# One stage's split into high and low halves in another order: the low half behind the next chunk's sum, the projection one chunk later

## The chip, the cores and the metric

The kernel runs on one core of one Trainium2 chip. A core has five engines that run their own instruction streams and meet in semaphores: TensorE (PE, matrix products), VectorE (DVE), ScalarE (ACT), GpSimd (POOL) and SyncE (SP, which here only issues DMAs). The metric is the device time of one launch in microseconds (us), the median of several runs. A launch works on a batch of 8 images.

## The reference

Two layers on x of 8 x 256 x 128 x 128 in float32. Cut to what matters:

```python
# layer 0
h = relu(einsum('bchw,oc->bohw', x, pw1_w) + pw1_b)
# ... a mask of the k best of 256 channels and six offsets per image, from means of h
outs = [depthwise(h[:, :128] * mask, w_i(image)) for w_i in (3x3, 5x5, 7x7)]
out = einsum('bchw,oc->bohw', concat(outs), pw_w[:, :384]) + pw_b
y = out + x
# layer 1
x_proj = einsum('bchw,mc->bmhw', y, w_in)            # 256 -> 16 channels
f = fft2(x_proj)                                     # its magnitudes set a gain per frequency
x_enh = ifft2(f * gain).real
result = y + einsum('bmhw,cm->bchw', x_enh, w_out)
```

## The kernel before, in words

The 8 images run one after the other, and each goes through stages. Stage A makes h, stage C makes the three depthwise convolutions as matrix products and writes them to a DRAM tensor `conv_out`, stage D makes y and its projection on 16 channels, stage E starts the two-dimensional Fourier transform. What follows of layer 1 for one image is folded into the stages A and C of the next. The change lies in stage D.

Stage D goes over the image in 32 chunks of 4 image rows (512 pixels). Loops `j` over 8 groups of 4 chunks are written out four times (`s` = 0 to 3); the first group stands ahead of the loop. The text calls the chunks of one image 0 to 31. For chunk c:

- SP loads the chunk's convolutions (`load_g`, L432, 768 KB, into one of four buffers `gl`) and its piece of x (`load_x`, L291, 512 KB, into one of four buffers `xr`), and stores the finished block (`store_y`, L438, 512 KB). All three go into the same DMA queue, in the order store of c, load_g of c+4, load_x of c+4. The loads of c+4 wait for the sum of chunk c, whose buffers they take.
- ACT turns the convolutions into float16 (`convert`, L646, the high half), makes the high half of the finished block (`high_block`, L651) and adds the bias to x (`add_bias`, L657, two instructions).
- POOL subtracts the high half of the convolutions from them (L535, the low half).
- PE makes the 1x1 product (`pointwise`): 6 products of the high half, 6 with the low half of the weights, 6 of the low half of the convolutions (L1373). Between the first 6 and the second 6 stands `project` of an earlier chunk (L1385, 16 small products from the high and low half of a finished block).
- DVE adds product, bias and x into `yst` (`block_sum`, L974, two instructions, two buffers `yst`), makes the low half of the block (`low_block`, L980) and takes the projection out of PSUM (`project_out`, L984).

The order on each engine is the order in which the code is written; semaphores name the chunk. `convert` of chunk c also waits until `pointwise` of c-2 is done. `block_sum` waits until the store from the same `yst` buffer, that of c-2, has landed:

```python
dve.wait_ge(y_out[g], n * YI + j * 32 + 16 * (s // 2 + 1))
```

Stage E begins on PE at L1405, after the last `project_out`.

Of the kernel before, what the change touches and what calls it, by code (L numbers as in the profile page):

```python
# [19 lines left out]
NCH = P // ROWS  # L20
# [51 lines left out]
def build(nc, t):  # L72
    with ExitStack() as ctx:
# [3 lines left out]
        def sem(name):  # L77
            return ctx.enter_context(nc.semaphore(name))
# [156 lines left out]
        yh_done, yl_done = sem("yh_done"), sem("yl_done")  # L235
# [13 lines left out]
        CX, C2, CV, CS = XSLOTS, 2, 2, 2  # L249
# [5 lines left out]
        J4 = NCH // 4  # L255
# [287 lines left out]
        def _(act):  # L543
# [97 lines left out]
            def phase_d(n):  # L641

                def convert(j, s):
                    act.wait_ge(g_in[s], n * (16 * NCH // 4) + j * 16 + 16)
                    act.wait_ge(pw_ready, n * NCH + j * 4 + (s + 1))
                    S.copy(gh[s % 2], gl[s]).then_inc(gh_done, 1)  # L646

                def high_block(j, s):
                    act.wait_ge(x_used, n * XQ + j * 4 + (s + 1 + CX + 2 * NCH))
                    act.wait_ge(xp_ready, n * NCH + j * 4 + (s + 1))  # L650
                    S.copy(y_hl[0][s % 2], yst[s % 2]).then_inc(yh_done, 1)  # L651

                def add_bias(j, s):
                    act.wait_ge(x_in[s], n * XI + j * 16 + (2 * XI1 + 16))
                    act.sem_inc(passed["act"], 1)
                    for h in range(KH):
                        S.activation(xr[s][:, h, :], xr[s][:, h, :], ACT.Identity,  # L657
                                     bias=k["pwb"][:, h:h + 1]).then_inc(xb_done, 1)

                act.wait_ge(g_early, n * 16 + 16)  # L660
                act.sem_inc(passed["act"], 1)
                for s in range(2):
                    convert(0, s)
                    add_bias(0, s)
                for s in range(2, 4):
                    convert(0, s)
                    high_block(0, s - 2)
                    add_bias(0, s)
                with act.Fori(1, J4) as j:
                    for s in range(4):  # L670
                        convert(j, s)
                        high_block(j + (s - 2) // 4, (s - 2) % 4)
                        add_bias(j, s)
                for s in range(2, 4):
                    high_block(J4 - 1, s)

# [28 lines left out]
            phase_b(0)  # L705
            phase_c(0)
            phase_d(0)
            phase_e1(0)
            with act.Fori(1, B) as n:
                high_input(n, 0, 0)  # L710
                high_input(n, 0, 1)
                magnitudes(n - 1)
                phase_a(n)
                for g in range(4):
                    columns_back(n - 1, g)
                phase_b(n)
                rows_back(n - 1)
                phase_c(n)
                phase_d(n)
                phase_e1(n)  # L720
# [7 lines left out]
        def _(dve):  # L728
# [2 lines left out]
            dve.sem_inc(lo_done, C2)  # L731
            dve.sem_inc(t_ready, CV)
            dve.sem_inc(xp_out, C2)
            dve.sem_inc(v_low, 1)
            V.memset(ones[:, :], 1.0).then_inc(setup, 1)
            V.memset(ones16[:, :], 1.0).then_inc(setup, 1)
# [229 lines left out]
            def phase_d(n):  # L966

                def block_sum(j, s):
                    g = s % 2
                    dve.wait_ge(pw_ready, n * NCH + j * 4 + (s + 1 + C2))  # L970
                    dve.wait_ge(xb_done, n * (KH * NCH) + j * 8 + KH * (s + 1))
                    dve.wait_ge(y_out[g], n * YI + j * 32 + 16 * (s // 2 + 1))
                    for h in range(KH):
                        ins = V.scalar_tensor_tensor(out=yst[g][:, h, :], in0=ps[2 * g + h][:, :], scalar=1.0 / (PW1_SCALE * PW_SCALE),  # L974
                                                     in1=xr[s][:, h, :], op0=ALU.mult, op1=ALU.add)
                    ins.then_inc(x_used, 1)

                def low_block(j, s):
                    dve.wait_ge(yh_done, n * NCH + j * 4 + (s + 1))
                    V.tensor_tensor(y_hl[1][s % 2], yst[s % 2], y_hl[0][s % 2], ALU.subtract).then_inc(yl_done, 1)  # L980

                def project_out(j, s):
                    dve.wait_ge(xp_ready, n * NCH + j * 4 + (s + 1 + C2))
                    V.tensor_reduce(xproj[:, :, bass.ds((j * 4 + s) * ROWS, ROWS)].rearrange("p m y -> p y m"),  # L984
                                    ps[4 + s % 2][:, 0:ROWS * 2 * M].rearrange("p (y t m) -> p y m t", y=ROWS, t=2),
                                    AX.X, ALU.add).then_inc(xp_out, 1)

                for s in range(2):
                    block_sum(0, s)
                    low_block(0, s)  # L990
                for s in range(2, 4):
                    block_sum(0, s)
                    project_out(0, s - 2)
                    low_block(0, s)
                with dve.Fori(1, J4) as j:
                    for s in range(4):
                        block_sum(j, s)
                        project_out(j + (s - 2) // 4, (s - 2) % 4)
                        low_block(j, s)
                for s in range(2, 4):  # L1000
                    project_out(J4 - 1, s)

            done = [0]
# [144 lines left out]
            phase_b(0)  # L1148
            phase_c(0, False)
            phase_d(0)  # L1150
            phase_e1(0)
            with dve.Fori(1, B) as n:
                low_input(n, 0, 0)
                low_input(n, 0, 1)
                magnitudes(n - 1)
                phase_a(n, True)
                phase_b(n)
                rows_back(n - 1)
                phase_c(n, True)
                phase_d(n)  # L1160
                phase_e1(n)
# [23 lines left out]
        def _(pe):  # L1185
# [172 lines left out]
            def phase_d(n):  # L1358

                def pointwise(j, s, projected):  # L1360
                    g = s % 2
                    pe.wait_ge(gh_done, n * NCH + j * 4 + (s + 1))
                    pe.wait_ge(x_used, n * XQ + j * 4 + (s + CX + 2 * NCH - 1))
                    parts = [a.rearrange("p (t y q x) -> p q y t x", t=NTX, y=ROWS, q=3) for a in (gh[g], glo[g])]
                    for i, (w, d) in enumerate(((pwh, 0), (pwl, 0), (pwh, 1))):
                        if i == 1 and projected:
                            project(j + (s - 2) // 4, (s - 2) % 4)
                        if d == 1:
                            pe.wait_ge(glo_done, n * NCH + j * 4 + (s + 1 + C2))
                            pe.sem_inc(passed["pe"], 1)  # L1370
                        for h in range(KH):
                            for q in range(3):
                                mm = T.matmul(ps[2 * g + h][:, :], w[:, q, h * P:(h + 1) * P], parts[d][:, 2 - q if g else q],  # L1373
                                              start=(i == 0 and q == 0), stop=(i == 2 and q == 2), skip_group_check=True)
                    mm.then_inc(pw_ready, 1)

                def project(j, s):
                    g = s % 2
                    pe.wait_ge(yl_done, n * NCH + j * 4 + (s + 1))
                    pe.wait_ge(xp_out, n * NCH + j * 4 + (s + 1))  # L1380
                    pe.sem_inc(passed["pe"], 1)
                    for part, cols in ((0, 2 * M), (1, M)):
                        for r in range(ROWS):
                            for h in range(KH):
                                mm = T.matmul(ps[4 + g][:, r * 2 * M:r * 2 * M + cols], y_hl[part][g][:, h, r * P:(r + 1) * P],  # L1385
                                              win[:, h, 0:cols],
                                              start=(part + r + h == 0), stop=(part == 1 and r == ROWS - 1 and h == KH - 1),
                                              skip_group_check=True)
                    mm.then_inc(xp_ready, 1)

                pe.wait_ge(fc_dve, n * FD + FD)
                for s in range(4):
                    pointwise(0, s, s > 1)
                with pe.Fori(1, J4) as j:
                    for s in range(4):
                        pointwise(j, s, True)
                for s in range(2, 4):
                    project(J4 - 1, s)

            def phase_e1(n):  # L1400
# [217 lines left out]
```

## Time and profile before

| what | us |
|---|---|
| median of 3 runs | 4639.05 |
| lowest and highest run | 4632.45, 4649.88 |
| the profiled execution's own time | 4658.6 |
| span of the profile | 4656.8 |
| DVE busy in the span | 3518.8 |
| PE busy in the span | 3818.9 |

The profile is one execution; a row gives a group of instructions or one instruction with its start, its duration and, in brackets, how long its engine was idle before it and what ended that. The rows of stage D stand further below. The eight images repeat the same stages about every 565 us; stage D of the first runs from 336 to 516.6 us.

### The profile page before, as it was taken

Reading aid. Unit: us, or ns where it says so; the run is one execution under the profiler, and the core shown is the slowest. Engines: PE = TensorE matmul, PEld = TensorE weight load, DVE = VectorE, ACT = ScalarE, POOL = GpSimd, SP = SyncE. Lnnn points to the kernel's source line nnn. Section 1 sums busy time; section 2 is a strip of 40 time slices with the busy share of each in tenths; the row PEclk is TensorE's granted clock in tenths of the full one; section 3 lists DMA queues with packets and bytes.
Section 4 is the critical chain, followed back from the end, with each engine's and each line's share of the span. In section 5 each row is a group of like instructions: output and inputs, shape, how many; then the busy total and the mean of one; then the engine's idle time right before and its main releaser. Section 6 shows DMA issues by size and latency. Waiting matters only on the chain.

```text
span 4656.8 us, 105236 instructions
## 1 busy us (share of the span) xinstructions
PE 3818.9 (82%) x31008; PEld 2507.5 (54%) x31008; DVE 3518.8 (76%) x5949; ACT 2818.1 (61%) x4521; POOL 1475.0 (32%) x1416
## 2 busy tenths in 40 slices
PE   7788879888797887978978879787897888888862
PEld 4674557535575355744567445673466634566340
DVE  5787679786797767977679667896669876797853
ACT  5677557565575655766656656566556565666630
POOL 1345213351143502435024440335303252133510
PEclk9899999999899998999989999899998999999975
DMA  5369639995499954999459984699747997389939
GB/s 160 121 202 346 236 110 314 328 345 194 121 326 337 335 171 145 336 337 311 162 179 328 340 299 143 203 340 339 269 143 234 331 337 257 119 275 333 347 135 302
DMA packets 869381, 1186.41 MB, mean 255 GB/s; under 512 B 122622, under 2 KB 519343, under 8 KB 869072
## 3 DMA queue, kind: packets, MB, share of 16 engines
q1 hardware_dynamic: 819920, 1144.61, 73.2%
q0 software_dynamic: 49152, 37.87, 3.7%
q8 instruction: 171, 2.80, 0.2%
q14 instruction: 138, 1.13, 0.1%
HBM read 666.27 MB, written 478.15 MB: 246 GB/s over the span
## 4 chain that ended last, share of the span: by engine, by line
DVE 29%; PE 27%; issue 13%; DMA 12%; SPq 6%; ACT 5%; DVEq 1%; ACTq 0%
DMA xr<-in_x 8%; DVE work L919 7%; DVE arena L980 6%; PE ps L1373 5%; PE ps L1318 5%; PE ps L1230 4%; DVE work L924 3%; DVE xr L943 2%; DVE yst L974 2%; PE ps L1214 2%; ACT arena L651 2%; DMA out<-xr 2%; SPq L383 2%; DVE work L770 2%; PE ps L1237 1%
## 5 line engine op out<-in xcount | busy, mean ns | idle before, releaser
L1318 PE MATMUL ps<-work,arena 128*128 128x384 f16 x3072 | 1046.7, 341 | 114.0 <-DVE work L924 48.7
L980 DVE TENSOR_TENSOR arena<-yst,arena 128x1024 f16<-128x1024 f32 x256 | 701.0, 2738 | 284.3 <-ACT arena L651 284.3
L500 POOL DMA_DIRECT2D ends<-arena x384 | 209.9, 549 | 2049.5 <-DVE arena L779 1209.1
L1318 PE MATMUL ps<-work,side 128*128 128x224 f16 x3072 | 807.0, 263 | 2.9 <-ACT side L597 1.6
L1373 PE MATMUL ps<-work,pwh 128*128 128x512 f16 x3072 | 728.8, 388 | 94.1 <-issue 93.6
L1318 PE MATMUL ps<-work,ends 128*128 128x192 f16 x3072 | 764.8, 249 | 0.0
L919 DVE TENSOR_TENSOR work<-work,k_mask 128x2304 f16<-128x2304 f16 x512 | 691.3, 1350 | 5.3 <-PE ps L1318 1.5
L535 POOL TENSOR_TENSOR work<-work 128x1536 f16<-128x1536 f32 x128 | 397.4, 3104 | 604.5 <-ACT work L646 604.5
L1318 PEld LDWEIGHTS ps<-work,arena 128*128 (+1 forms) x3072 | 442.7, 144 | 249.2 <-issue 230.4
L1373 PEld LDWEIGHTS ps<-work,pwh 128*128 128x128 f16 x3072 | 305.7, 100 | 475.9 <-issue 131.0
L535 POOL TENSOR_TENSOR work<-arena,work 128x1536 f16<-128x1536 f32 x128 | 399.4, 3120 | 287.2 <-ACT work L646 287.2
L1318 PEld LDWEIGHTS ps<-work,ends 128*128 128x128 f16 x3072 | 442.1, 144 | 67.9 <-issue 10.0
L516 POOL DMA_DIRECT2D ends<-arena x768 | 454.4, 592 | 41.8 <-issue 5.2
L1318 PEld LDWEIGHTS ps<-work,side 128*128 128x128 f16 x3072 | 455.9, 148 | 11.6 <-issue 11.1
L597 ACT COPY side<-arena 64x1920 f16 (+1 forms) x256 | 458.2, 1796 | 4.6
L625 ACT COPY work<-ps 128x384 f32<-128x384 f32 x512 | 245.1, 483 | 355.5 <-PE ps L1318 313.4
L974 DVE SCALAR_TENSOR_TENSOR yst<-ps,xr 128x512 f32<-128x512 f32 x512 | 326.8, 677 | 154.3 <-PE ps L1373 136.9
L770 DVE TENSOR_TENSOR work<-xr,work 128x512 f16<-128x512 f32 x512 | 329.2, 686 | 115.4 <-ACT work L564 114.1
L943 DVE TENSOR_TENSOR xr<-ps,xr 128x512 f32<-128x512 f32 x512 | 327.6, 681 | 95.6 <-PE ps L1301 94.9
L1373 PE MATMUL ps<-work,pwl 128*128 128x512 f16 x1536 | 392.1, 393 | 0.0
L1230 PE MATMUL ps<-w1h,work 128*128 128x128 f16 x4096 | 390.9, 221 | 0.0
L779 DVE SCALAR_TENSOR_TENSOR arena<-ps,arena 128x128 f16<-128x128 f32 (+1 forms) x1024 | 225.6, 282 | 182.1 <-ACT arena L577 180.2
(202 smaller groups left out, 6756.3 us busy)
## 6 DMA issues: line engine op xcount, KB each, us to landing
xr<-in_x SPq DMA_DIRECT2D x512, 512.0 KB, 7.3
block_out<-yst SPq DMA_DIRECT2D x256, 512.0 KB, 5.8
xr<-block_out SPq DMA_DIRECT2D x256, 512.0 KB, 6.0
out<-xr SPq DMA_DIRECT2D x256, 512.0 KB, 5.2
conv_out<-work SPq DMA_DIRECT2D x512, 192.0 KB, 4.8
conv_out<-yst SPq DMA_DIRECT2D x512, 192.0 KB, 4.8
arena<-conv_out SPq DMA_DIRECT2D x128, 768.0 KB, 7.9
work<-conv_out SPq DMA_DIRECT2D x120, 768.0 KB, 7.9
```

The source lines that it names most:

```text
L516: pool.dma_start(corners[q0:q0 + n_p:TX, tx, to:to + RUN], block[p0:p0 + n_p:TX, sx, at:at + RUN])\
L535: PL.tensor_tensor(glo[s % 2], gl[s], gh[s % 2], ALU.subtract).then_inc(glo_done, 1)
L597: S.copy(rows[p, x, to:to + RUN], block[p, x, at:at + RUN]).then_inc(side_done[i], 1)
L625: S.copy(gst[slot].rearrange("p (g e s) -> p g e s", e=2, g=GROUPS), conv_groups(ps[s][:, 0:OUT3]))\
L770: ins = V.tensor_tensor(low, xr_tiles(s)[:, h], high, ALU.subtract)
L919: V.tensor_tensor(toep[i][:, h, :, 0:T1].rearrange("p c (e f) -> p c e f", e=3), v.unsqueeze(2).to_broadcast([P, VCH, 3, VEL]), k["mask1"] ...
L943: ins = V.tensor_tensor(xr[g][:, h, :], ps[4 + h][:, :], xr[g][:, h, :], ALU.add)
L974: ins = V.scalar_tensor_tensor(out=yst[g][:, h, :], in0=ps[2 * g + h][:, :], scalar=1.0 / (PW1_SCALE * PW_SCALE), in1=xr[s][:, h, :], op0= ...
L980: V.tensor_tensor(y_hl[1][s % 2], yst[s % 2], y_hl[0][s % 2], ALU.subtract).then_inc(yl_done, 1)
L1230: mm = T.matmul(ps[2 + g][:, r * P:(r + 1) * P], part[g][:, h, r * P:(r + 1) * P], w[:, h, 0:P], start=False, stop=(r == ROWS - 1 and h == ...
L1318: return T.matmul(out, lhs, rhs, start=start, stop=stop, skip_group_check=True)
L1373: mm = T.matmul(ps[2 * g + h][:, :], w[:, q, h * P:(h + 1) * P], parts[d][:, 2 - q if g else q], start=(i == 0 and q == 0), stop=(i == 2 a ...
```

## The change

On DVE `low_block` of a chunk no longer stands behind the same chunk's sum but behind the sum of the next chunk. On ACT `high_block` of chunk c-2 changes places with `add_bias` of chunk c. The projection is taken one chunk further back, on PE (`project` of c-3 instead of c-2 inside `pointwise` of c) and on DVE (`project_out`). Since low and sum are now a chunk apart, `block_sum` waits for the low half of the chunk two before, whose `yst` buffer it overwrites, and the semaphore `yl_done` starts at 2. No instruction of work is added or dropped, and SP and POOL keep their order.

```diff
                 for s in range(2, 4):
                     convert(0, s)
+                    add_bias(0, s)
                     high_block(0, s - 2)
-                    add_bias(0, s)
                 with act.Fori(1, J4) as j:
                     for s in range(4):
                         convert(j, s)
+                        add_bias(j, s)
                         high_block(j + (s - 2) // 4, (s - 2) % 4)
-                        add_bias(j, s)
...
+            dve.sem_inc(yl_done, C2)
...
                     dve.wait_ge(xb_done, n * (KH * NCH) + j * 8 + KH * (s + 1))
+                    dve.wait_ge(yl_done, n * NCH + j * 4 + (s + 1))
                     dve.wait_ge(y_out[g], n * YI + j * 32 + 16 * (s // 2 + 1))
...
-                for s in range(2):
+                for s in range(4):
                     block_sum(0, s)
-                    low_block(0, s)
-                for s in range(2, 4):
-                    block_sum(0, s)
-                    project_out(0, s - 2)
-                    low_block(0, s)
+                    if s > 0:
+                        low_block(0, s - 1)
+                    if s > 2:
+                        project_out(0, s - 3)
                 with dve.Fori(1, J4) as j:
                     for s in range(4):
                         block_sum(j, s)
-                        project_out(j + (s - 2) // 4, (s - 2) % 4)
-                        low_block(j, s)
-                for s in range(2, 4):
+                        low_block(j + (s - 1) // 4, (s - 1) % 4)
+                        project_out(j + (s - 3) // 4, (s - 3) % 4)
+                low_block(J4 - 1, 3)
+                for s in range(1, 4):
                     project_out(J4 - 1, s)
...
                         if i == 1 and projected:
-                            project(j + (s - 2) // 4, (s - 2) % 4)
+                            project(j + (s - 3) // 4, (s - 3) % 4)
...
-                    pe.wait_ge(yl_done, n * NCH + j * 4 + (s + 1))
+                    pe.wait_ge(yl_done, n * NCH + j * 4 + (s + 1 + C2))
...
-                    pointwise(0, s, s > 1)
+                    pointwise(0, s, s > 2)
...
-                for s in range(2, 4):
+                for s in range(1, 4):
                     project(J4 - 1, s)
```

DVE in the loop of stage D, the second half of one turn (chunks s = 2 and 3), before. The sum's two instructions read the PSUM banks `ps`, and the number tells the chunk: ps0 and ps1 for even chunks, ps2 and ps3 for odd ones; `project_out` reads ps4 for even and ps5 for odd chunks. `arena` holds the two halves of the block. ISA and REGISTER_ALU rows only compute addresses.

```order
L974 SCALAR_TENSOR_TENSOR yst<-ps0,xr1 128x512
L974 SCALAR_TENSOR_TENSOR yst<-ps1,xr1 128x512
L984 ISA
L984 TENSOR_REDUCE work4<-ps4 128x4x16
L980 TENSOR_TENSOR arena<-yst,arena 128x1024
L970 REGISTER_ALU
L971 REGISTER_ALU
L974 SCALAR_TENSOR_TENSOR yst<-ps2,xr1 128x512
L974 SCALAR_TENSOR_TENSOR yst<-ps3,xr1 128x512
L984 ISA
L984 TENSOR_REDUCE work4<-ps5 128x4x16
L980 TENSOR_TENSOR arena<-yst,arena 128x1024
```

The same place in the changed kernel, where the lines are two further down (L974 became L976, L980 became L982, L984 became L986):

```order
L976 SCALAR_TENSOR_TENSOR yst<-ps0,xr1 128x512
L976 SCALAR_TENSOR_TENSOR yst<-ps1,xr1 128x512
L982 TENSOR_TENSOR arena<-yst,arena 128x1024
L985 REGISTER_ALU
L986 ISA
L986 TENSOR_REDUCE work4<-ps5 128x4x16
L971 REGISTER_ALU
L972 REGISTER_ALU
L976 SCALAR_TENSOR_TENSOR yst<-ps2,xr1 128x512
L976 SCALAR_TENSOR_TENSOR yst<-ps3,xr1 128x512
L982 TENSOR_TENSOR arena<-yst,arena 128x1024
L986 TENSOR_REDUCE work4<-ps4 128x4x16
```

The low half now stands directly behind a sum and belongs to the chunk before it, and the reduction reads the other parity's bank, since it is three chunks back instead of two.

ACT at the first chunk of a turn, before and changed; L646 is `convert`, L651 `high_block`, L657 the two instructions of `add_bias`:

```order
L646 CAST work3<-work3 128x1536
L649 ISA
L650 REGISTER_ALU
L651 CAST arena<-yst 128x1024
L654 REGISTER_ALU
L657 ACTIVATE xr0<-xr0,k_pwb 128x512 x2
```

```order
L646 CAST work3<-work3 128x1536
L654 REGISTER_ALU
L657 ACTIVATE xr0<-xr0,k_pwb 128x512 x2
L649 ISA
L650 REGISTER_ALU
L651 CAST arena<-yst 128x1024
```

The high half moved behind the bias of a chunk that is two further on.

DVE from the last chunk of the stage to stage E, changed; before, the loop's last sum, reduction and low half were followed by two reductions and L1017:

```order
L976 SCALAR_TENSOR_TENSOR yst<-ps2,xr1 128x512
L976 SCALAR_TENSOR_TENSOR yst<-ps3,xr1 128x512
L982 TENSOR_TENSOR arena<-yst,arena 128x1024
L986 TENSOR_REDUCE work4<-ps4 128x4x16
L996 REGISTER_ALU
L996 COMPARE_AND_BRANCH
L982 TENSOR_TENSOR arena<-yst,arena 128x1024
L986 TENSOR_REDUCE work4<-ps5 128x4x16
L986 TENSOR_REDUCE work4<-ps4 128x4x16
L986 TENSOR_REDUCE work4<-ps5 128x4x16
L1019 COPY work2<-ps1 128x512
```

Behind the last sum two low halves and four reductions now stand, where one low half and three reductions stood.

## Rows read from the trace of the kernel before

**Rows 1.** Stretches of stage D: busy PE, PEld, DVE, ACT, POOL; clock, DMA share, GB/s.

```profile
375.00:500.00 125.00, 108.48 (x812) 50.82 (x813) 99.95 (x96) 88.19 (x96) 73.12 (x24) 0.97 1.01 343
4330.00:4455.00 125.00, 104.44 (x800) 49.08 (x799) 99.76 (x95) 86.23 (x93) 71.39 (x23) 0.99 1.00 339
480.00:500.00 20.00, 16.66 (x132) 8.07 (x133) 15.36 (x17) 14.45 (x16) 11.04 (x4) 1.00 1.00 332
2660.00:2680.00 20.00, 16.96 (x134) 8.00 (x133) 16.90 (x16) 14.16 (x16) 11.36 (x4) 1.00 1.04 365
```

**Rows 2.** Line views: idle before L974; L980's durations (min/median/max) and idle before.

```profile
  PE ps L1373: 136.9, 18
...
L980 DVE TENSOR_TENSOR arena<-yst,arena x256: 1225/2842/3286, 350.0 to 4465.7; 128x1024 f16<-128x1024 f32 x128
...
  ACT arena L651: 284.3, 256
```

**Rows 3.** Timeline of about two chunks (start, duration, instruction, idle before).

```profile
421.39 1.47 ACT L646 CAST work<-work 128x1536 f16<-128x1536 f32 x1 [1.25 <-DMA work<-conv_out]
421.71 1.27 DVE L974 SCALAR_TENSOR_TENSOR yst<-ps,xr 128x512 f32<-128x512 f32 x2
422.90 0.28 DVE L984 TENSOR_REDUCE work<-ps 128x128 f32 x1
422.94 3.11 POOL L535 TENSOR_TENSOR work<-work 128x1536 f16<-128x1536 f32 x1 [2.24 <-ACT work L646]
423.09 1.05 ACT L651 CAST arena<-yst 128x1024 f16<-128x1024 f32 x1 [0.22 <-DVE yst L974]
424.04 1.33 ACT L657 ACTIVATE xr<-xr,k_pwb 128x512 f32<-128x512 f32 x2
424.17 2.97 DVE L980 TENSOR_TENSOR arena<-yst,arena 128x1024 f16<-128x1024 f32 x1 [0.98 <-ACT arena L651]
427.06 1.27 DVE L974 SCALAR_TENSOR_TENSOR yst<-ps,xr 128x512 f32<-128x512 f32 x2
427.99 3.11 POOL L535 TENSOR_TENSOR work<-work 128x1536 f16<-128x1536 f32 x1 [1.94 <-ACT work L646]
432.11 1.27 DVE L974 SCALAR_TENSOR_TENSOR yst<-ps,xr 128x512 f32<-128x512 f32 x2
```

**Rows 4.** SP's issues by timeline, then issue to landing by DMA views of single batches.

```profile
430.46 0.42 SPq L291 DMA_DIRECT2D xr<-in_x  x1
433.62 0.40 SPq L438 DMA_DIRECT2D block_out<-yst  x1
...
xr<-in_x SPq DMA_DIRECT2D x1, 512.0 KB, 7.3
...
block_out<-yst SPq DMA_DIRECT2D x1, 512.0 KB, 5.5
```

**Rows 5.** Line view of the stores L438: microseconds from issue to landing.

```profile
DMA to landing us min/median/max: 2.7/5.8/7.9
```

**Rows 6.** Timeline: first sum of image one, then the end of its stage D.

```profile
346.46 1.29 DVE L974 SCALAR_TENSOR_TENSOR yst<-ps,xr 128x512 f32<-128x512 f32 x2 [17.47 <-PE ps L1373]
...
504.20 3.10 POOL L535 TENSOR_TENSOR work<-arena,work 128x1536 f16<-128x1536 f32 x1 [2.84 <-ACT work L646]
510.23 1.46 PE L1373 MATMUL ps<-work,pwh 128*128 128x512 f16 x6
511.88 1.29 DVE L974 SCALAR_TENSOR_TENSOR yst<-ps,xr 128x512 f32<-128x512 f32 x2
515.65 0.57 PE L1385 MATMUL ps<-win,arena 128*128 128x32 f16 x16 [3.04 <-DVE arena L980]
516.26 0.29 DVE L984 TENSOR_REDUCE work<-ps 128x64 f32<-128x128 f32 x1 [0.56 <-PE ps L1385]
516.61 1.65 PE L1405 MATMUL ps<-k_dft_fwd,work 128*128 128x128 f32 x6 [0.39 <-DVE work L984]
```

## The prediction, as it was put on record before the run

> **What bounds the kernel now.** The change touches stage D alone, so the kernel's other stages are left aside. Three views were read: the stretches of stage D, the waits of the two DVE lines that move, and the timeline of single chunks.
>
> The stretches [rows 1] show the DMA engines at a share of 1.00 to 1.01 and 339 to 343 GB/s through the middle of the stage, in the first image and in the last. A chunk moves 768 + 512 + 512 KB = 1.835 MB, so at 341 GB/s it takes 5.38 us. The sums agree: the first starts at 346.46 and the last, 31 chunks later, at 511.88 [rows 6], which is 5.34 us a chunk. The stretch of 125 us holds 125 / 5.34 = 23.4 chunks, so a chunk costs PE 108.48 / 23.4 = 4.63 us, DVE 4.27, ACT 3.77 and POOL 3.1 [rows 1]. None of them fills the 5.34. Yet the transfers do not run at one rate: one stretch of 20 us moves 332 GB/s at a share of 1.00, another 365 at 1.04 [rows 1]. So in part the stage is held by its own loop: loads are issued only when a sum has freed their buffers.
>
> The waits say what delays the sum. Apart from the start of each stage (136.9 us in 18 waits) no wait for PE stands in front of L974, while L980 waits for ACT's high half every time, 284.3 us in 256 [rows 2], 1.11 us each. The timeline [rows 3] shows what comes on top. L980 takes 1.23 us at best but 2.84 in the median [rows 2]. The one that starts at 424.17 ends at 427.14, and POOL's subtraction ends at 422.94 + 3.11 = 426.05: it ends 1.09 us after POOL. As it began inside POOL's operation and needs 1.23 us alone, only about 0.15 us of it was done before POOL ended. The two exclude each other. The sum behind it starts at once, at 427.06, a full chunk after the sum at 421.71.
>
> Which chunk's data is POOL working on there? The conversion of chunk c runs beside the sum of c-2. With the sum at 421.71 called c-2, POOL's operation at 422.94 is that of chunk c, and the sum of c itself starts at 432.11, 6.06 us after this operation's end. It stands behind L980 of c-1, which POOL's next operation (427.99 to 431.10) has blocked in turn. In a word, each sum is one POOL operation later than its own data asks for.
>
> **The change, part by part.** *DVE's order.* The sum of c now stands behind the low half of c-2. That one is blocked by POOL's operation on c, no longer by that on c+1, and ends about 1.1 us after it. Behind it come 0.28 us of L984 and then the sum: POOL's end + 1.4. PE needs the low half of the convolutions for its last 6 products, 1.46 us [rows 6], so the sum can start at POOL's end + 1.5 to 1.6. That is 6.06 - 1.56 = 4.5 us earlier, measured from the arrival of its data.
>
> *What that is worth.* The sum's end lets SP issue the store and the next loads. If sums come 4.5 us sooner after their data, loads come sooner and the DMA queue grows longer by as much. It has a lid: there are two buffers `yst`, so the sum of c waits until the store of c-2 has landed. A store is issued about 0.2 us after the sum's end (1.27 us) and lands 5.8 us later [rows 5], together 7.3 us after the sum's start, where two chunks leave 10.3 to 10.7. So 3.0 us remain for a longer queue before DVE waits for the store instead. Behind that wait stand the low half of c-1 and a reduction, which PE wants a chunk later; so it delays nothing else. How long is the queue now? The x issued at 430.46 lands 7.3 us later, at 437.8; the store issued at 433.62 lands at 439.1, 1.3 us behind it [rows 4]. A store of 512 KB takes 1.3 us in the queue and waits 4.2 in front of it here, 4.5 in the median (5.8 - 1.3). It would wait up to 7.5.
>
> What a longer queue brings no row shows. Lower bound: nothing, 341 GB/s is what these transfers give. Upper bound: the best stretch's 365 GB/s held all the time, 5.03 us a chunk. I take 356 GB/s, two thirds of the way, 5.15 us: a share of 1.00 beside 1.04 says that engines do run dry at times, and a queue two thirds longer should catch most of that, not all. After the first sum 28 batches are issued (the loads of the chunks 4 to 31): 28 x (5.38 - 5.15) = **6.4 us** an image. PE at 4.63 still fits.
>
> *The end of the stage.* Now POOL's last operation ends at 507.30 and stage E starts on PE at 516.61 [rows 6], 9.3 us later. After the change: 1.46 us for PE's 6 products and about 0.1 for the hand-over, the last sum 1.29, low half of chunk 30 1.23, L984 0.28, low half of chunk 31 1.23, L984 0.28, the last projection 0.57, its L984 and the hand-overs 0.7: 7.1 us. **2.2 us** an image saved, although 1.5 us of work more (one low half, one L984) stands behind the last sum.
>
> *ACT's order.* The high half now follows the bias, which waits for x. Two chunks on, x lands 1.3 us behind the convolutions, inside the conversion's 1.47 us [rows 3], so this costs nothing; the high half ends 1.47 + 1.33 + 1.05 = 3.9 us after the conversion's start, about 0.7 us before POOL ends (1.55 + 3.11 = 4.66). It stays hidden behind POOL's block; without that cover 1.05 us a chunk would show. *PE's project* a chunk further back finds its low half ready; if not, PE has 5.15 - 4.63 = 0.5 us a chunk to wait in. The wait on `yl_done` in front of the sum is for an instruction of DVE's own that has ended: nothing.
>
> **The sum.** 6.4 + 2.2 = 8.6 us an image, 8 images: 69 us. The profiled execution's own 4658.6 becomes 4590. It ran 0.4% above the median of 4639.05; against that, 4639 - 69 = **4570 us**, 1.5% faster. About 0.5% of the median, 23 us, is what a measurement can tell from no change.
>
> **Rivals.** *The transfers are at their rate anyway.* 341 GB/s is the limit of this mix and the longer queue is only a longer queue; DVE's wait for ACT turns into a wait for the store's landing. For it: all images agree on 339 to 343, and the queue is never empty mid-stage [rows 1, 4]. Against it: 332 and 365 in stretches of one kind. Only the end remains: 8 x 2.2 = 18 us, 4621. The Trainium skill (Perfetto Trace Analysis, What "DMA-bound" means) says that where particular DMA engines or the descriptor generation bind, large descriptors are what matters; by that rule reordering engines gains nothing here, which is this rival.
>
> *The queue brings all of it.* 365 GB/s throughout: 28 x 0.35 + 2.2 = 12.0 us an image, 96 us, 4543. PE's 4.63 us would allow more still.
>
> *Slower: the lock turned round.* If L980 starts in the gap between two POOL operations (now 1.94 to 2.24 us [rows 3]) but less than 1.2 us before the next, either POOL waits for it, up to 1.23 us, or it is caught by that operation, and the sum is again one operation late, at POOL's end + 1.08 + 0.28 instead of the present + 1.0. It decides where the low half starts later than about 0.8 us after POOL's end. The loop from a load to the sum that frees its buffer spans four chunks; made longer by 0.4 + 1.23 = 1.6 us it costs up to 0.4 us a chunk, 28 x 0.4 x 8 = 90 us; if the queue absorbs it and the rate falls to the 332 GB/s of the slow stretch, 5.53 us a chunk, 34 us. With both ends, 4673 to 4729; I name 4690. Against it: the high half ends before POOL does, so L980 starts inside POOL's operation as now. The Trainium skill (SBUF — State Buffer, Who interferes with whom) says that a DVE operation with two SBUF inputs and a GpSimd one that reads SBUF exclude each other, and that the one that issues first holds the port until its end. The 1.09 us after POOL's end agree with it for POOL first; no row of this kernel shows DVE first.
>
> **Chances.** My forecast 0.47, all of the queue 0.2, transfers at their rate 0.2, the lock 0.1, the rest 0.03. The range reaches from a little beyond the second case, 4515, as PE leaves room there, to a little beyond 4621: 4515 to 4640. Faster by over 0.5%: the first two and a small part of the third, 0.70; within: 0.19; slower: 0.11.
>
> **What would show it.** Right: the idle before the low half (L982 there) for ACT falls well below 284 us; the sum starts less than 4.5 us after POOL's end on its chunk; a new idle stands before the sum, ended by the landing of `block_out<-yst`; the stores' landing time rises from 5.8 to about 8 us; the middle of stage D moves over 350 GB/s. Wrong: the landing time rises and the rate stays at 341 (first rival); POOL's operations start late or grow beyond 3.1 us, or the sum still starts 6 us or more after POOL's end on its chunk (third).

## The result, and the profile after

The changed kernel takes 4529.00 us (median of 4 runs, 4524.44 to 4529.94), the kernel before 4639.75 us in the runs beside it: a ratio of 0.9758, 95% interval 0.9738 to 0.9777, or 110.7 us less. The forecast was 69 us less. Against the profiled execution of before, 4658.6 us, the profiled one of after has 4529.07 us (span 4527.3), 129.5 us less.

The middle of stage D, 100 us of image one, busy time of PE, PEld, DVE, ACT and POOL, then clock, DMA share and GB/s. The window is shorter than that of [rows 1], as the stage now ends at 500. Before:

```profile
375.00:475.00 100.00, 87.38 (x646) 40.66 (x646) 80.50 (x76) 70.06 (x76) 58.98 (x19) 0.97 1.01 346
```

After:

```profile
375.00:475.00 100.00, 94.65 (x692) 40.95 (x690) 68.79 (x83) 74.00 (x82) 63.38 (x21) 1.00 1.07 379
```

A DMA share of 1.01 was not full: the same engines now show 1.07 and move 379 GB/s, more than the best stretch of [rows 1]. PE does more in the same 100 us (692 operations beside 646), and DVE is busy for 12 us less, since it is blocked less.

The line views of the changed kernel that answer to [rows 2, 5]: the idle time before the sum L976 (us, times), the low half L982 with its durations (min/median/max), and the stores L438 from issue to landing. No idle time at all stands before L982.

```profile
  DMA block_out<-yst: 347.8, 215
  PE ps L1375: 146.5, 29
...
L982 DVE TENSOR_TENSOR arena<-yst,arena x256: 1214/1906/2127, 351.0 to 4335.8; 128x1024 f16<-128x1024 f32 x128
...
DMA to landing us min/median/max: 2.7/8.2/9.4
```

The wait of 284.3 us for ACT [rows 2] is gone, and a wait of 347.8 us for the store's landing has come in front of the sum. The timeline of about two chunks, which answers to [rows 3]:

```profile
412.09 3.11 POOL L535 TENSOR_TENSOR work<-arena,work 128x1536 f16<-128x1536 f32 x1 [1.79 <-ACT work L646]
413.06 1.29 DVE L976 SCALAR_TENSOR_TENSOR yst<-ps,xr 128x512 f32<-128x512 f32 x2 [1.49 <-DMA block_out<-yst]
...
414.27 2.00 DVE L982 TENSOR_TENSOR arena<-yst,arena 128x1024 f16<-128x1024 f32 x1
...
416.20 0.28 DVE L986 TENSOR_REDUCE work<-ps 128x128 f32 x1
...
416.91 3.11 POOL L535 TENSOR_TENSOR work<-work 128x1536 f16<-128x1536 f32 x1 [1.72 <-ACT work L646]
...
417.97 1.03 ACT L651 CAST arena<-yst 128x1024 f16<-128x1024 f32 x1
418.01 1.29 DVE L976 SCALAR_TENSOR_TENSOR yst<-ps,xr 128x512 f32<-128x512 f32 x2 [1.54 <-DMA block_out<-yst]
...
419.22 1.88 DVE L982 TENSOR_TENSOR arena<-yst,arena 128x1024 f16<-128x1024 f32 x1
...
422.77 1.29 DVE L976 SCALAR_TENSOR_TENSOR yst<-ps,xr 128x512 f32<-128x512 f32 x2 [1.47 <-DMA block_out<-yst]
```

The low half at 414.27 ends at 416.27, 1.07 us after POOL (412.09 + 3.11 = 415.20): it is still blocked by POOL's operation. But the sum of that operation's chunk is now the next one, at 418.01, 2.81 us after POOL's end instead of 6.06, and 1.54 of these are the wait for the landing. The sums stand 4.95 and 4.76 apart.

The end of stage D in image one, which answers to [rows 6]:

```profile
490.31 3.11 POOL L535 TENSOR_TENSOR work<-arena,work 128x1536 f16<-128x1536 f32 x1 [1.76 <-ACT work L646]
...
495.25 1.29 DVE L976 SCALAR_TENSOR_TENSOR yst<-ps,xr 128x512 f32<-128x512 f32 x2 [0.54 <-PE ps L1375]
...
496.46 1.22 DVE L982 TENSOR_TENSOR arena<-yst,arena 128x1024 f16<-128x1024 f32 x1
...
497.79 1.22 DVE L982 TENSOR_TENSOR arena<-yst,arena 128x1024 f16<-128x1024 f32 x1
...
499.92 0.29 DVE L986 TENSOR_REDUCE work<-ps 128x64 f32<-128x128 f32 x1 [0.51 <-PE ps L1387]
500.27 2.50 PE L1407 MATMUL ps<-k_dft_fwd,work 128*128 128x128 f32 x10 [0.38 <-DVE work L986]
```

Stage E starts 6.85 us after POOL's last end (493.42), where it was 9.3.

**Where the time came from.** From the loads of chunk 4 to those of chunk 31 there are 28 batches. Counted by the landings of x they took 149.8 to 152.9 us an image before and 137.7 to 138.6 after, 13.0 us less in the mean; from the last x to stage E it is 2.45 us less. (13.0 + 2.45) x 8 = 124 us of the 129.5 between the two profiled executions.

**The loop of four chunks.** A sum frees the buffers for loads that are four chunks ahead, so its steps, added up, give four chunks, whatever it is that binds: what tells is which step changes from kernel to kernel. From the starts, ends and landings in each trace (means over 8 images, chunks 8 to 29, in us), for these two kernels and for some of the experiments below:

| kernel | load g to landing | to conversion | to POOL's end | to the sum | to the load of g | sum of steps | a chunk |
|---|---|---|---|---|---|---|---|
| before | 7.94 | 0.17 | 4.65 | 6.38 | 2.32 | 21.46 | 5.38 |
| after | 9.58 | 0.11 | 4.66 | 2.87 | 2.39 | 19.61 | 4.90 |
| e11, POOL 3/4 | 7.86 | 0.11 | 3.92 | 6.08 | 2.32 | 20.30 | 5.08 |
| e4, POOL half | 8.16 | 0.11 | 3.20 | 5.93 | 2.32 | 19.72 | 4.93 |
| e8, after, POOL half | 9.58 | 0.11 | 3.20 | 4.31 | 2.40 | 19.60 | 4.90 |
| e3, lead of three | 7.78 | 0.11 | 4.66 | 2.08 | 2.30 | 16.93 | 5.61 |

The change took 3.51 us out of the step to the sum; the queue gave 1.64 of them back as a later landing; the rest, 1.85 / 4 = 0.46 us, is what each chunk became shorter.

One step of the old order stands out. In the rows before, e11 and e4 the step to the sum is a chunk and 1.0 us more (6.38 - 5.38, 6.08 - 5.08, 5.93 - 4.93), since the sum of c stands behind POOL's operation on c+1. So one of the four chunks of lead went into this step, and three were left for the others: (7.94 + 0.17 + 4.65 + 1.00 + 2.32) / 3 = 5.36. The change gave that chunk of lead back.

### The profile page after: what moved, and what is told of

It is laid out like the page before. It is cut to its first block, busy times and chain, and to the rows that moved or that the text cites. A ratio compares the mean times of both kernels' runs of the same rounds, so it can differ in the third digit from the quotient of the medians.

```text
span 4527.3 us, 105535 instructions
## 1 busy us (share of the span) xinstructions
PE 3827.4 (85%) x31008; PEld 2482.0 (55%) x31008; DVE 3285.1 (73%) x5949; ACT 2801.5 (62%) x4521; POOL 1477.4 (33%) x1416
## 4 chain that ended last, share of the span: by engine, by line
PE 28%; issue 25%; DVE 18%; POOL 11%; DMA 9%; SPq 4%; ACT 4%; DVEq 1%; POOLq 0%; ACTq 0%
POOL work L535 9%; PE ps L1320 8%; PE ps L1232 5%; DVE work L920 4%; DMA block_out<-yst 3%; PE ps L1216 3%; DVE work L925 2%; DVE work L771 2%; DMA arena<-conv_out 2%; PE ps L1239 2%; PE ps L1221 2%; DMA out<-xr 1%; ACT side L597 1%; PE ps L1228 1%; DVE xr L944 1%
## 5 line engine op out<-in xcount | busy, mean ns | idle before, releaser
L1375 PE MATMUL ps<-work,pwh 128*128 128x512 f16 x3072 | 753.0, 383 | 158.4 <-issue 93.4
L976 DVE SCALAR_TENSOR_TENSOR yst<-ps,xr 128x512 f32<-128x512 f32 x512 | 329.9, 686 | 548.0 <-DMA block_out<-yst 347.8
L1375 PEld LDWEIGHTS ps<-work,pwh 128*128 128x128 f16 x3072 | 269.3, 98 | 631.0 <-issue 377.1
L982 DVE TENSOR_TENSOR arena<-yst,arena 128x1024 f16<-128x1024 f32 x256 | 466.7, 1823 | 0.0
L1375 PE MATMUL ps<-work,pwl 128*128 128x512 f16 x1536 | 380.8, 384 | 0.0
L564 ACT ACTIVATE work<-xr 128x512 f16<-128x512 f32 x512 | 315.5, 621 | 72.2 <-DMA xr<-in_x 45.6
```

The costliest lines, as they stand in the source:

```text
L564: ins = S.activation(xh[s % 2][:, h, :].rearrange("p (t r x) -> p t r x", t=4, r=TY), xr_tiles(s)[:, h], ACT.Identity, accum_out=xs[:, h, ...
```

## The experiments

**ScalarE's order taken back (e1, and once more as e12).** The changed kernel, with ACT as before:

```diff
                         convert(j, s)
-                        add_bias(j, s)
                         high_block(j + (s - 2) // 4, (s - 2) % 4)
+                        add_bias(j, s)
```

> The changed kernel with ACT's old order (high half ahead of the bias). Theory (the sum now follows the POOL operation on its own chunk, so loads go out earlier and the DMA queue grows): ACT's order has no part in it, since the low half waits for POOL's end in both orders: 4529, within 0.5%. Rival (ACT's new order is what takes the wait for the high half off DVE): at least a third of the 111 us gained goes, 4565 or more.

4521.69 us (4519.47 to 4525.04), ratio to the kernel before 0.9725, 0.9708 to 0.9741. The line view of its sum L976, idle before it:

```profile
  DMA block_out<-yst: 348.8, 225
  PE ps L1375: 175.6, 26
```

The same picture as after. Since the ratio lies a little below that of the changed kernel, it was run again:

> The changed kernel with ScalarE's old order, once more and beside the changed kernel itself on one chip. If ScalarE's new order has no part in the gain, the two agree within 0.2% (9 us); if it costs something, because the high half is made later, this one is 5 to 15 us faster than the changed kernel of the same call.

4524.38 us (4521.99 to 4528.74), ratio 0.9738, 0.9716 to 0.9760. A second timing of the changed kernel beside it (e13) gave no result, so only the ratios to the kernel before can be compared, and their intervals overlap: 0.9725 and 0.9738 without ACT's new order, 0.9758 with it. ACT's order has no part in the gain. Whether it costs a tenth of a per cent or two stays open; no run here was shown to be faster than the changed kernel with all of the computation in it.

**ScalarE's order alone, and the projection alone (e2, e5).** The kernel before, with one part of the change each:

```diff
                         convert(j, s)
-                        high_block(j + (s - 2) // 4, (s - 2) % 4)
                         add_bias(j, s)
+                        high_block(j + (s - 2) // 4, (s - 2) % 4)
```

> The kernel before with ACT's new order alone, so the high half comes 1.33 us later in each chunk. Theory (the low half is blocked until POOL's operation ends, whenever it starts inside it): DVE's idle time for ACT ahead of L980 rises from 284 to about 284 + 256 x 1.3 = 620 us, and the time stays at 4640 within 0.5%. Rival (DVE's wait for ACT is time on the path): slower by up to 1.3 x 256 = 330 us, 4700 or more.

4650.09 us (4638.66 to 4655.82), ratio 0.9998, 0.9987 to 1.0010. Its line view of the low half L980, durations and idle before it:

```profile
L980 DVE TENSOR_TENSOR arena<-yst,arena x256: 1224/2057/2070, 350.8 to 4457.2; 128x1024 f16<-128x1024 f32 x128
...
  ACT arena L651: 473.1, 256
```

The low half waits for ACT for 189 us more than before (less than was expected), is blocked by POOL for as much less, and the time is the same. So the 284.3 us for ACT [rows 2] lay inside POOL's block and were worth nothing by themselves.

```diff
                         block_sum(j, s)
-                        project_out(j + (s - 2) // 4, (s - 2) % 4)
+                        project_out(j + (s - 3) // 4, (s - 3) % 4)
                         low_block(j, s)
...
                         if i == 1 and projected:
-                            project(j + (s - 2) // 4, (s - 2) % 4)
+                            project(j + (s - 3) // 4, (s - 3) % 4)
```

> The kernel before with only the projection taken one chunk further back on PE and DVE; low half in its old place. Theory: PE is not what holds the sum, 4640 within 0.5%, perhaps 5 us more for the longer end of the stage. Rival (PE's wait for the low half inside the product holds the stage): faster by 30 us or more.

4641.54 us (4633.84 to 4655.93), ratio 0.9988, 0.9974 to 1.0003: no change either. What is left of the change is DVE's order with the projection moved along: e1 has these two parts without ACT's and keeps the whole gain, and what the projection is for, e10 shows.

**The projection brought near again (e10).** The changed kernel, with the projection of c-2 instead of c-3 on PE and DVE:

```diff
                         low_block(j + (s - 1) // 4, (s - 1) % 4)
-                        project_out(j + (s - 3) // 4, (s - 3) % 4)
+                        project_out(j + (s - 2) // 4, (s - 2) % 4)
...
                         if i == 1 and projected:
-                            project(j + (s - 3) // 4, (s - 3) % 4)
+                            project(j + (s - 2) // 4, (s - 2) % 4)
```

> The changed kernel with the projection back at two chunks on PE and DVE; the low half stays behind the next chunk's sum. Theory: the projection inside the product of c needs the low half of c-2, which ends 1.1 us after POOL's operation on c; behind it stand 0.55 us of projection and 12 products, 2.6 us, so the sum starts about 4.5 us after POOL's end instead of 2.85 (6.06 before): half of the gain, 4570 to 4600. Rival (only DVE's order counts): 4529 within 0.5%.

5062.36 us (5060.39 to 5066.56), ratio 1.0896, 1.0878 to 1.0914. The expectation missed by far. The page's rows of the sum and of POOL's subtraction (busy, mean ns, then idle before and its releaser):

```profile
L976 DVE SCALAR_TENSOR_TENSOR yst<-ps,xr 128x512 f32<-128x512 f32 x512 | 329.8, 686 | 1099.7 <-PE ps L1375 1043.7
...
L535 POOL TENSOR_TENSOR work<-work 128x1536 f16<-128x1536 f32 x128 | 502.3, 3925 | 588.9 <-ACT work L646 588.9
```

And its timeline of two and a half chunks:

```profile
1000.57 1.29 DVE L976 SCALAR_TENSOR_TENSOR yst<-ps,xr 128x512 f32<-128x512 f32 x2 [3.38 <-PE ps L1375]
1001.78 1.21 DVE L982 TENSOR_TENSOR arena<-yst,arena 128x1024 f16<-128x1024 f32 x1
1001.88 4.07 POOL L535 TENSOR_TENSOR work<-work 128x1536 f16<-128x1536 f32 x1 [1.92 <-ACT work L646]
...
1003.14 0.55 PE L1387 MATMUL ps<-win,arena 128*128 128x32 f16 x16 [1.55 <-DVE arena L982]
...
1006.51 1.29 DVE L976 SCALAR_TENSOR_TENSOR yst<-ps,xr 128x512 f32<-128x512 f32 x2 [3.32 <-PE ps L1375]
...
1012.89 1.29 DVE L976 SCALAR_TENSOR_TENSOR yst<-ps,xr 128x512 f32<-128x512 f32 x2 [3.76 <-PE ps L1375]
1014.03 3.09 POOL L535 TENSOR_TENSOR work<-arena,work 128x1536 f16<-128x1536 f32 x1 [2.14 <-ACT work L646]
1014.10 4.11 DVE L982 TENSOR_TENSOR arena<-yst,arena 128x1024 f16<-128x1024 f32 x1
```

With the low half behind the next sum, a projection only two chunks back closes a ring: sum of c-1, low half of c-2, PE's projection of c-2 (L1387, which waits 1.55 us for L982), PE's remaining products of c, sum of c. Nothing in it overlaps, and it takes 5.94 us here (1000.57 to 1006.51). Where the low half at 1014.10 starts 0.07 us behind POOL's operation, it takes 4.11 us and the ring is longer still. So the third part of the change is no ornament: it keeps DVE's new order off PE's path.

The same trace shows the lock the other way round, as the third rival had it: when L982 starts first, POOL's operation takes 4.07 us instead of 3.09. In this trace 175 low halves begin between two POOL operations, 0.05 to 0.34 us ahead of the next one, and the median of these operations is 4.07. How much of the 419 us above the kernel before is ring and how much lock was not separated. The Trainium skill (SBUF — State Buffer, Who interferes with whom) says that the one that issues first holds the port for its whole instruction; the trace agrees in both directions: L982 ends 1.08 us behind POOL's end when POOL was first, POOL grows by 0.97 us when DVE was first.

**A shorter lock in the kernel before (e4, e11).** POOL subtracts a half, or three quarters, of each chunk, in the old order:

```diff
-                        PL.tensor_tensor(glo[s % 2], gl[s], gh[s % 2], ALU.subtract).then_inc(glo_done, 1)
+                        PL.tensor_tensor(glo[s % 2][:, 0:G // 2], gl[s][:, 0:G // 2], gh[s % 2][:, 0:G // 2], ALU.subtract).then_inc(glo_done, 1)
```

> The kernel before; POOL subtracts only the first half of a chunk's convolutions, so the low half of the rest is stale and the output not the reference's. Theory (the low half of the block ends 1.1 us after POOL's operation, and the sum stands behind it): POOL's operation falls to about 1.6 us, L980 still ends 1.1 us after it or runs in 1.23 us, the sums come about 1.5 us sooner after their data, which is half of what the change brought: 4570 to 4600. Rival (the wait for ACT's high half sets when the low half ends, POOL's length does not matter): 4640 within 0.5%.

4539.31 us (4536.65 to 4546.35), ratio 0.9777, 0.9760 to 0.9793: more gain than expected. Its middle of stage D:

```profile
375.00:475.00 100.00, 90.77 (x690) 42.67 (x689) 64.87 (x82) 74.93 (x82) 33.58 (x21) 1.00 1.07 376
```

POOL's operation has 1.65 us instead of 3.10, and its stores land in 6.6 us. That is most of the change's gain with nothing reordered: what held the kernel before was POOL's operation in the path from a load to its sum. With a queue only 0.8 us longer than before (5.8) the transfers run at 376 GB/s.

> The kernel before with GpSimd subtracting three quarters of each chunk's convolutions (about 2.33 us instead of 3.1); the rest of their low part is never made, so the output is not the reference's. The sums then come 0.78 us sooner after the chunk's transfer. Half the operation took 1.5 us off and gave 108 us. Theory, the rate saturates early: a store that lands 0.4 us later (about 6.2 us) already gives 360 to 370 GB/s, so well over half of the gain is there: 4560 to 4590 us. Rival, the gain goes by the time taken from the lock: half of 108 us, about 4590 to 4615 us. Both would call 4590 open.

4587.17 us (4579.43 to 4593.60), ratio 0.9877, 0.9847 to 0.9907: 60 us less by the medians, a little over half of e4's 105 for half of its cut (POOL's operation has 2.37 us, 0.73 less). It lies at the border of both expectations and doesn't tell them apart. The loop says more: the loads land as before (7.86 beside 7.94 us), so the cut is not yet taken up by the transfers. The middle of stage D in image one:

```profile
375.00:475.00 100.00, 89.92 (x686) 42.23 (x685) 79.49 (x81) 74.36 (x82) 48.37 (x21) 1.00 1.06 371
```

Image one is among this kernel's shorter ones (4.96 to 5.18 us a chunk); over all images a chunk takes 5.08 us, or 361 GB/s. The table of the loop shows where it went: 0.73 us are gone from POOL's own step, 0.30 from the step to the sum, which stands behind the next operation. Over three chunks of lead the 0.73 us should give 0.24 us a chunk; measured are 0.30.

**Loads later in the changed kernel (e3).** SP issues the loads three chunks ahead of the store instead of four:

```diff
                 with sp.Fori(1, J4 - 1) as j:
                     for s in range(4):
-                        load_d(j + (s + 3) // 4, (s + 3) % 4)
+                        load_d(j + (s + 2) // 4, (s + 2) % 4)
                         store_y(j, s)
```

> The changed kernel with SP issuing the loads of a chunk one chunk later, three chunks ahead instead of four; no other engine's order changes. Theory (the length of the DMA queue sets the rate): the stores' landing time falls from 7.1 us to about 4.5, the rate mid-stage falls from 359 to 340 GB/s or less, the sums are 5.3 us or more apart, 4630 to 4670. Rival (the queue is only longer, the gain came from DVE's order and its shorter waits): 4529 within 1%.

4712.15 us (4702.81 to 4717.79), ratio 1.0135, 1.0116 to 1.0155: slower than the kernel before, which was not expected. (The 7.1 us and 359 GB/s that the expectation starts from take in other transfers and the end of the stage; the changed kernel's stores alone land in 8.2 us, and its middle moves 379 GB/s.) The middle of stage D in e3, and from the line view of its sum (L977 there) the idle before it:

```profile
375.00:475.00 100.00, 81.64 (x607) 35.56 (x606) 62.49 (x73) 65.62 (x72) 55.47 (x18) 1.00 0.99 331
```

```profile
  PE ps L1376: 311.5, 238
```

The wait for the store is gone and the sum stands 2.08 us behind POOL's end, closer than in the changed kernel, yet a chunk takes 5.61 us: the steps, 16.93 us now, have to be covered by three chunks. The stores land in 5.6 us. One chunk of lead less costs 183 us here, and DVE's old order, too, had used one up.

**What binds after the change (e6, e7, e8).** First the bytes: from chunk 4 on only half of the partitions of g are loaded.

```diff
+                    half = slice(0, P // 2) if free else slice(0, P)
-                    sp.dma_start(gl[s].rearrange("p (x f) -> p x f", x=NTX),
+                    sp.dma_start(gl[s].rearrange("p (x f) -> p x f", x=NTX)[half],
```

> The changed kernel with load_g bringing only 64 of 128 partitions from chunk 4 on (384 KB less per chunk, the rest stale, output not the reference's). Theory (the changed stage is held by its transfers at about 372 GB/s): the transfers need 3.9 us a chunk, PE's 4.63 is next, the sums come 4.7 us apart, 4470 to 4490. Rival (the engines' order with two buffers holds 4.93 us, the transfers only fit in): 4529 within 0.5%.

4466.68 us (4464.79 to 4470.95), ratio 0.9617, 0.9601 to 0.9633, 62 us below the changed kernel:

```profile
375.00:475.00 100.00, 97.89 (x720) 42.51 (x719) 70.08 (x86) 77.36 (x85) 65.30 (x21) 1.00 1.07 306
```

Fewer bytes pay at once, at 4.63 us a chunk. PE is busy for 97.89 of 100 us there, while the DMA share still reads 1.07, at 306 GB/s, and the sums still wait 274.4 us for landings: which of the two binds next was not told apart.

Then the wait: the stores are issued from ACT's queue, so that they don't stand behind the loads in SP's.

```diff
                 def store_y(j, s):
-                    sp.wait_ge(x_used, n * XQ + j * 4 + (s + 1 + 2 * NCH + CX))
...
+                    act.wait_ge(x_used, n * XQ + j * 4 + (s + 1 + 2 * NCH + CX))
...
+                        store_y(j + (s - 2) // 4, (s - 2) % 4)
                         convert(j, s)
```

> The changed kernel with the stores of the block issued by ACT, ahead of the conversion two chunks on, in a DMA queue of their own. Theory: the stores no longer stand behind older loads, they land in 4 us or less instead of 8.2, DVE's 348 us of waiting for them go, the queue of loads grows until its four buffers are all on order; 4.93 us a chunk may fall to 4.8, 4500 to 4529. Rival (372 GB/s is all these transfers give): 4529 within 0.5%; slower if ACT's waits for the sum delay the conversion.

4535.86 us (4534.03 to 4541.17), ratio 0.9767, 0.9750 to 0.9783. From the line view of its sum (L982 there), the idle before it:

```profile
  PE ps L1381: 286.7, 230
...
  DMA block_out<-yst: 19.7, 18
```

The wait of 347.8 us falls to 19.7 and nothing is gained; the middle moves 377 GB/s. In its place the loads take longer to land, 11.6 us instead of 9.58. That wait was only where the limit showed.

Last, POOL's operation halved in the changed kernel, with the line of e4:

> The changed kernel with GpSimd subtracting only the first half of each chunk's convolutions; the other half of their low part is never made, so the output is not the reference's. Theory: after the change the chunks go by at what the transfers give, 4.93 us each, and GpSimd's lock no longer holds anything, so only the end of the stage gains, by the 1.5 us that GpSimd's last operation is shorter, 8 times: about 4517 us (4505 to 4525), with the batches of loads still 4.9 us apart. Rival: GpSimd's lock still holds VectorE, so the chunks shorten towards TensorE's 4.6 us: 8 x 28 x 0.3 = 67 us less, 4460 us, with the sums 4.6 us apart.

4520.09 us (4516.87 to 4520.75), ratio 0.9728, 0.9700 to 0.9757. From its line views, the idle before the sum, and the low half's durations:

```profile
  DMA block_out<-yst: 509.0, 223
...
L982 DVE TENSOR_TENSOR arena<-yst,arena x256: 1211/1215/1226, 351.4 to 4322.6; 128x1024 f16<-128x1024 f32 x128
```

No low half is blocked any more, none above 1.23 us, and all of that went into the wait for the landing; a chunk takes 4.90 us as before it. The 105 us that this edit gave in the old order have shrunk to 9 (the ratios 0.9728 and 0.9758 have intervals that overlap). The time lies where it was expected, but not for the reason given: from the last x to stage E takes 10.07 us beside 10.29, so the end of the stage gives 0.2 us an image and not 1.5. PE's earlier products of the last chunk hold it there: the last six start at 493.70 in image one, though POOL ends at 490.65 + 1.64 = 492.29. The rival, that the lock still holds the changed kernel, falls.

## Why the prediction was right in its direction and short in size

**The reading of before held.** Each sum stood one POOL operation later than its data asked for (e4: shorten the operation and the time goes, with nothing else touched), and the wait for ACT was worth nothing (e2). The step to the sum, a chunk and 1.0 us long, says the same.

**The sum's place.** "POOL's end + 1.5 to 1.6" was 0.3 short even where no landing is waited for: 1.91 in e7, and 1.83 at the end of the stage (493.42 to 495.25). Measured mid-stage are 2.87; in front of the sum DVE waits about 1.5 us for the store, which the prediction had as the queue's lid, and that makes the sum 1.0 us later than in e7. The 4.5 us became 3.5. L982 still ends 1.08 us after POOL's end, and its idle time for ACT is 0. The stores land in 8.2 us; "about 8" was said.

**The step that failed is the rate: "I take 356 GB/s, two thirds of the way".** It was set between 341 and the best stretch's 365, and 28 x 0.23 = 6.4 us an image came of it. Measured: 1.835 MB in 4.90 us, 374 GB/s, above the upper bound, and 13.0 us an image; over 8 images this one term is short by 53 us, nearly all of the miss (41 us by the medians; 60 between the profiled executions, of which before's lay 19 us above its median). The upper bound was no bound: all stretches of before, the 365 too, were taken in a loop that waited. What would have given the size is the sum of the loop's steps: 21.46 us for four chunks, less 4.5, is 4.24 a chunk, well under anything that the transfers had shown. So the loop had to leave the bound altogether, and the question was only what the transfers give when nothing else holds them. That was worked out after the runs, with the loads' landing taken as it was. e11 agrees with it (its cut of 0.73 us over three chunks of lead makes 5.36 into 5.12; measured 5.08), and so does e4, whose loop would allow 4.88 and takes 4.93, about what the transfers give.

**The end of the stage**: 2.45 us an image measured beside 2.2.

**What was costed at nothing.** ACT's order: nothing that the intervals show (e1, e12). The wait on `yl_done`: no idle before L976 or L982 is put down to it. The projection on PE: nothing as it stands, but the text gave it one sentence, and e10 shows what it carries: 419 us above the kernel before, had it not moved along.

**The rivals.** *The transfers are at their rate anyway* fell: e4, e8 and the change itself move 376 to 379 GB/s mid-stage with the same loads and stores. The rule named beside it, the Trainium skill's (Perfetto Trace Analysis, What "DMA-bound" means), is for a kernel whose DMA engines or descriptor generation bind. The kernel before, at a share of 1.01, was not yet such a one. In the changed kernel e6, e7 and e8 show that the transfers bind; which part of them does, and whether larger descriptors would help, no run here shows. *The queue brings all of it* was the nearest, 4543, and still 14 us above the result, for the same reason as the rate. *The lock turned round* is rare in the changed kernel, where 234 of the 256 low halves start inside POOL's operation and only 5 between two operations, less than 0.7 us before the next; e10 shows that its price is real where it does.

## What to carry to other kernels

Where loads are issued when a later step frees their buffers, follow one chunk from its load to the load that reuses its buffer. The steps always add up to the chunks of lead times the time of a chunk, so the sum doesn't tell what binds. What tells is which step gives way when one is cut. In the old order a shorter POOL operation made the chunk shorter and left the loads' landing as it was (e11), so the loop was the bound, however full the DMA engines looked. After the change the same kind of cut went into the wait for the landing and left the chunk as it was (e8), so the transfers were. A step that is cut in such a loop pays its length over the lead, until the transfers themselves bind, and a step that holds a whole other chunk uses up a chunk of that lead. What the transfers give in the end can't be read from a stretch in which the loop still held them. And when a consumer is put further back, whoever uses its result in an in-order queue has to move back with it.

## What the runs showed of the hardware

The DMA share reads 1.01 at 346 GB/s and 1.07 at 379, for the same sizes of transfers, and 1.07 at 306 when half of g's partitions are left out (e6): a share near 1.0 is no full set of engines here. A DVE operation with two SBUF operands that meets POOL's subtraction ends 1.08 us after it (1.22 us alone), and POOL's grows from 3.10 to 4.07 when DVE's stands 0.1 us ahead: in both cases about 0.14 us of the second one's work gets done beside the first (1.22 - 1.08, and 1.21 - 0.10 - 0.97).
